# Key products of 25 more tiles moved from the edge stage's start into the feature loop of a graph layer

**Trace summary.** One profiled execution on the slowest core, in us unless ns is written; L12 is line 12 of the kernel. 1 busy time (PEld: TensorE's weight loads), 2 busy tenths in 40 slices (PEclk: granted clock), 3 DMA queues, 4 the chain that ended last, 5 costly groups with the idle time before them and its releaser, 6 DMA issues. The chain is left out here.

```text
span 1404.8 us, 24017 instructions
## 1 busy us (share of the span) xinstructions
PE 1058.9 (75%) x5817; PEld 787.9 (56%) x5817; DVE 1027.5 (73%) x2591; ACT 518.5 (37%) x1156; POOL 847.2 (60%) x891
## 2 busy tenths in 40 slices
PE   5898666675469788878888787977877797887782
PEld 4574444453346556656656566655556565665571
DVE  6765355454778788878888878888888888887557
ACT  3452431130134344334344344433433443343610
POOL 0441455463777777767777777777777777774000
PEclk9999887787679888889889889999999999899986
DMA  9425656453656656656666666665666666664105
GB/s 258 107 86 111 144 161 173 124 152 105 172 150 170 170 154 167 172 152 161 171 159 169 169 164 167 166 172 158 168 169 165 168 165 172 161 167 104 33 1 183
DMA packets 165874, 212.04 MB, mean 151 GB/s; under 512 B 49492, under 2 KB 131220, under 8 KB 165672
## 3 DMA queue, kind: packets, MB, share of 16 engines
q0 software_dynamic: 39984, 110.94, 32.0%
q1 hardware_dynamic: 117538, 97.15, 24.3%
q10 hardware_dynamic: 8306, 3.41, 1.1%
HBM read 165.93 MB, written 45.46 MB: 150 GB/s over the span
## 5 line engine op out<-in xcount | busy, mean ns | idle before, releaser
L753 POOL DMA_INDIRECT ring<-feat_d,idx x832 | 809.0, 972 | 340.4 <-issue 300.0
L1305 DVE TENSOR_TENSOR ring<-ring,bank 128x1024 f32<-128x1024 f32 x208 | 240.0, 1217 | 1.8 <-ACT bank L1511 1.8
L1753 PE MATMUL bank<-ring,hot 128*64 128x265 f32 x1664 | 209.9, 403 | 25.0 <-DVE ring L1305 25.0
L1788 PE MATMUL bank<-late,w_s 128*128 128x256 f32 x768 | 224.8, 452 | 3.5 <-ACT hT L1560 3.5
L1788 PEld LDWEIGHTS bank<-late,w_s 128*128 128x128 f32 x768 | 177.1, 234 | 36.5 <-ACT hT L1560 3.9
L1725 PE MATMUL bank<-w_s,hT 128*128 128x256 f32 x784 | 185.3, 391 | 0.8 <-ACT hT L1560 0.8
L1753 PEld LDWEIGHTS bank<-ring,hot 128*64 128x64 f32 x1664 | 120.1, 141 | 109.0 <-issue 35.9
L1704 PE MATMUL bank<-ident,lk 128*16 128x128 f32 x208 | 44.4, 356 | 178.4 <-DVE lk L1265 163.4
L1511 ACT ACTIVATE bank<-diff 128x64 f32<-128x64 f32 x52 | 11.8, 228 | 433.8 <-DVE diff L1289 401.7
L1725 PEld LDWEIGHTS bank<-w_s,hT 128*128 128x128 f32 x784 | 149.2, 195 | 21.6 <-ACT hT L1560 0.9
L1704 PEld LDWEIGHTS bank<-ident,lk 128*16 128x16 f32 x208 | 18.0, 105 | 195.6 <-DVE lk L1265 135.1
(11 more groups left out here) (271 smaller groups left out, 1632.7 us busy)
## 6 DMA issues: line engine op xcount, KB each, us to landing
parts_d<-zero SPq DMA_DIRECT2D x59, 265.0 KB
parts_d<-wout SPq DMA_DIRECT2D x208, 66.2 KB
lists<-dloc_d SPq DMA_DIRECT2D x104, 128.0 KB
ring<-feat_d,idx POOLq DMA_INDIRECT x832
parts<-parts_d SPq DMA_DIRECT2D x49, 265.0 KB
big<-in_x SPq DMA_DIRECT2D x7, 896.0 KB, 10.8
three<-in_x SPq DMA_DIRECT2D x49, 128.0 KB
out<-xnT SPq DMA_DIRECT2D x7, 896.0 KB, 4.2
```

The costliest lines, as they stand in the source:

```text
L753: pool.indirect_dma_start(out=ring[:, u * TI + q, 0:AW], out_offset=None, in_=feat_d, in_offset=bass.IndirectOffsetOnAxis(ap=idx[:, u, q:q ...
L1305: V.tensor_tensor(feats, feats, ex[:, g * TG:(g + 1) * TG, :].unsqueeze(3) .to_broadcast([P, TG, HEADS, HD]), ALU.mult).then_inc(S("scaled ...
L1753: mm = T.matmul(bank[2 + n][c * WIN:(c + 1) * WIN, 0:SW], hot[:, q, :], ring[:, u * TI + q, 0:SW], start=(j == 0), stop=(j == TG - 1))
L1788: mm = T.matmul(bank[6 + g][:, m % 2 * 2 * P:(m % 2 + 1) * 2 * P], w1_s[:, t, m * P:(m + 1) * P], xn2T[:, t, :], start=(t == 0), stop=(t = ...
```

**Old kernel.**

| | us |
|---|---|
| median of 3 runs | 1407.9 (1407.37 to 1408.62) |
| the profiled execution, time | 1406.96 |
| its span | 1404.8 |
| PE busy | 1058.9 (75%) |
| DVE busy | 1027.5 (73%) |
| POOL busy | 847.2 (60%) |
| ACT busy | 518.5 (37%) |
| mean granted TensorE clock | 0.867 |

**Computes.**

```python
xn = _layernorm(x)
h = (xn @ W).reshape(-1, H, DOUT)            # gnn: features that the edges gather
...
qkv = (x @ Wqkv).reshape(b, n, 3, h, d)      # mixer, x here is xn
q, k, v = (qkv[:, :, 0], qkv[:, :, 1], qkv[:, :, 2])
k = jax.nn.softmax(k, axis=1)                # over all nodes: needs the maximum of all keys
context = jnp.einsum('bnhd,bnhv->bhdv', k, v)
...
out = segment_sum(alpha[:, :, None] * h[src], dst)
```

**Modification.** EARLY is 48 in place of 23: tiles 23 to 47 have their key products, the copy of the keys and the running maximum in the feature loop, and only tile 48 has them in the third block.

```diff
     ROWS = NT * P + P
     XC = NT // 7
     CLEARED = 8
-    EARLY = 23
+    EARLY = NT - 1
```

**Estimate beforehand.** The prediction took the feature loop's tiles with keys as bound by TensorE and the edge loop as having no slack. 13 us added less 7 us regained made 6 us slower: 1413.5 us, range 1407 to 1421.

**After the run.** Run time went up by 0.67%.

| | before | after |
|---|---|---|
| median, measured side by side (us) | 1409.8 | 1420.1 |
| range of the runs (us) | 1406.9 to 1415.7 | 1414.2 to 1425.6 |
| profiled execution: time, span (us) | 1406.96, 1404.8 | 1410.17, 1408.4 |
| mean granted TensorE clock | 0.867 | 0.859 |

The ratio is 1.0067, 95% interval 1.0046 to 1.0088: 9.4 us slower (6.5 to 12.4).

The account below looks back on a forecast made before the run.

Parts of the forecast that it names:

- Step 1: Feature loop: a tile with key products takes 2.08 us and at full clock is bound by TensorE.
- Step 2: Feature loop: twenty-five tiles gain the keys, adding 13 us, between 9 us and 17 us.
- the lower bound: Feature loop: 25 x (2.08 - 1.74) = 9 us added if the slower pace hides every stall.
- Step 3: Feature loop: the slower pace hides part of the store stalls; VectorE waited twice, 7.1 us in all, for feat_d.
- Step 4: First gathers of the third block: of 25 us of TensorE products left out, only 7 us come back.
- Step 5: Edge loop: it has no slack, so an offset gained or lost before it carries to the end.
- The way to the other side: Feature loop grows under 5 us, emptier TensorE has better clock in first steps: about 1403 us; faster by over 0.2%, 0.12.
- some 3 us more if the key products ran at a clock of 0.84: Feature loop, against the forecast the other way: key products at clock 0.84 would cost some 3 us more.

**Why the direction was right and the loss larger than forecast.**

The change was forecast 6 us slower than before, as 13 us added in the feature loop less 7 us regained before the first scores; it measured 9.4 us slower (ratio 1.0067, 1.0046 to 1.0088) and in a second comparison 7.8 us.

**The main cause.** The key products went from a place where 18 of their 25 us lay beside gathers that take 20 us anyway, to a loop bound by TensorE, where they added 13 to 14 us. With the products in the loop and also repeated in the third block the kernel was 13.8 us slower than before (10.0 to 17.6); with the loop as before and the products left out of the third block it was 7.2 us faster (4.2 to 10.3). The difference, 6.6 us slower, is the change, and agrees with the 7.8 and 9.4 us measured for it. Both terms of the forecast, 13 and 7, lie inside these intervals. By the rows of the profiles the first is 13.4 us and the second 6.0 us at the scores of step 1: that is the part of the excess over 6 us that the profiles show. The clock was looked for on the wrong side.

**Step 1, the loop's bound: right.** It said that a tile with keys takes 2.08 us and is bound by TensorE. All added tiles between stalls ran at 2.08 us, with VectorE waiting some 0.9 us for TensorE in each.

**Step 2, the loop's cost, 13 us between 9 and 17: right in size, the lower bound misread.** In the first pair of profiles the last tile came 14.4 us later and the third block 12.4 us later, the rest being before's longer drain of stores (9.2 us from the last feature copy to the first gather, against 7.15 us). Over all profiles the third block starts at 155.7, 151.5 and 155.5 us with the loop of before, and at 168.1, 168.1, 167.9 and 166.4 us with that of the change: on the means 154.24 and 167.66, so 13.4 us. One execution of before was a poor base, as its start moves by 4 us by itself. The bound of 9 us took 1.74 us a tile for the tiles without keys, counted to 143.8 us, where TensorE ends its work on tile 48; VectorE's second store wait ends only at 146.54 us. From VectorE's copy of tile 23 to that of tile 48 it is 47.5 us, 1.90 us a tile, and the bound with every stall hidden is 25 x (2.08 - 1.90) = 4.5 us.

**Where the stalls seem to come from.** In each profile with the new loop ScalarE had one wait of 4.3 to 4.9 us for the store of hid_d, as it had one of 4.3 and 3.7 us in the two of before. Each time it is beside the store of 26 tiles' adst_d, 78 KB. Its issue and the end of ScalarE's wait, in the kernel before and in the changed one:

```profile
114.00 2.32 ACTq L631 DMA_DIRECT2D adst_d<-adst_p  x1
...
126.45 0.27 ACT L621 ACTIVATE hot<-bank 64x128 f32<-64x128 f32 x1 [4.31 <-DMA hid_d<-hot]
```
```profile
122.41 1.62 ACTq L631 DMA_DIRECT2D adst_d<-adst_p  x1
...
133.98 0.27 ACT L621 ACTIVATE hot<-bank 64x128 f32<-64x128 f32 x1 [4.92 <-DMA hid_d<-hot]
```

The store landed 12.5 and 11.7 us after its issue, at 126.5 and 134.1 us. In all eight profiles the wait ends within 0.5 us of that landing. The Trainium skill's page "DMA: Bandwidth & Descriptors", section Specifications, asks for at least 512 B per transfer for full rate. The trace agrees in kind: the view of DMA of the changed kernel in 120 to 140 us has

```profile
q10 hardware_dynamic: 3474, 0.72, 31.2%
q1 hardware_dynamic: 1424, 1.08, 28.0%
...
adst_d<-adst_p ACTq DMA_DIRECT2D x1, 78.0 KB, 11.7
```

(packets, MB, share of the 16 engines). The queue with the 24-byte rows of adst_d moved less and took more, and beside it the feature stores landed after 6.0 us (median of three), where the median from 100 to 170 us is 2.7. That this store causes the stall is argued from these rows; no run took it away.

**Step 3, "the slower pace hides the stores' waits in part": right, and a small part.** VectorE's 7.1 us of waits for feat_d vanished, but ScalarE's for hid_d stayed (8.5 us from 100 to 168 us, after 10.6), and its longest, 4.9 us, now held up the keys' copy behind it in each tile and with it VectorE (3.9 us) and TensorE. In the first profile of before the 25 tiles' 47.5 us are 13.0 more than 25 x 1.38; in the first of the changed kernel their 62.0 us are 10.0 more than 25 x 2.08. So this pair has 3.0 us of stalls hidden, and 25 x 0.70 - 3.0 = 14.5 us, which the last tile's 14.4 us confirms. The other profiles have 10.0 us of stalls (before) and 8.4 and 9.1 us (changed), so the hidden part is known to some 2 us only.

**Step 4, 7 us regained before the first scores: right there, less one step on.** From the first gather to the first use of gathered rows it took 28.6, 28.7 and 28.8 us in the three profiles with 26 tiles' products at the start of the third block, and 21.9 to 22.0 in the five with those of 13 tiles or of one: 6.7 us. With 13 of the tiles left there, their 14.5 us of products cost nothing. But from the first gather to the scores of step 1 it took 48.0 us on average in the first three and 42.0 in the other five: of the 6.7 us only 6.0 were left one step on. So the sum at step 1 is 13.4 - 6.0 = 7.4 us, not 6, and 7.4 lies in the intervals of both comparisons (6.5 to 12.4, 4.5 to 11.0).

**Step 5, an offset of the start carries to the end, as the edge loop has no slack: right only from step 22 on**, where all profiles keep theirs to some 0.3 us. Between steps 3 and 21 executions of one kernel part by up to 6 us, and the second profile of before, 4.0 us ahead at step 1, was 0.6 us ahead at step 22. Three profiles of the changed kernel end at +3.8, +9.9 and +7.8 us, two of before at 0 and -0.6. The means differ by about 7.4 us, nearer to the timed 7.8 and 9.4 than the first pair's 3.6 us of span.

**The way to the other side.** It let the loop grow by under 5 us, where it grew by 13.4, and gave an emptier TensorE a better clock in the first steps. The opposite came, in the view of windows of the changed kernel (PE, PEld, DVE, ACT, POOL busy, clock, DMA share, GB/s):

```profile
170.00:190.00 20.00, 0.37 (x8) 0.29 (x8) 2.48 (x7) 0.09 (x1) 15.13 (x17) 0.50 0.73 207
190.00:205.00 15.00, 8.48 (x50) 5.02 (x50) 8.29 (x14) 2.03 (x5) 11.52 (x12) 0.56 0.69 216
```

and in the kernel before:

```profile
155.00:182.00 27.00, 26.91 (x112) 19.37 (x112) 11.24 (x28) 15.61 (x27) 15.44 (x16) 0.94 0.59 160
182.00:200.00 18.00, 8.18 (x54) 5.15 (x54) 11.11 (x21) 2.39 (x6) 13.30 (x14) 0.72 0.65 204
```

TensorE stood idle from about 174.4 to 190.6 us, the granted clock was 0.50, the lower of its two levels (1.2 GHz), and the first work after it was slower. It is the likely reason for 0.4 of the 0.7 us that were gone again at step 1's scores: four transposes on the way to them, shown at the end, took that much longer. The rest is not fixed. In the five executions that shared these slow transposes it took 19.5 to 20.6 us from the first use of gathered rows to step 1's scores, in the other three 19.1 to 19.5.

The forecast also named some 3 us more if the key products ran at a clock of 0.84; from its own figures, 25 x 1.01 us at full clock divided by 0.84, it is 4.8 us more. It did not come: over the moved tiles (98.5 to 161 us) the granted clock was 0.97 in all three profiles of the changed kernel, against 0.93 and 0.95 over the same tiles before.

**What stays open.** What makes executions part by up to 6 us in steps 3 to 21, and so whether any of the 0.4 and 2.0 us between 7.4 at step 1 and the two timed losses is the change's own.

**What to carry to other kernels.**

Work beside a wait costs only what outlasts the wait: 13 tiles' products beside 20 us of gathers were free, 26 tiles' 26 us cost 6.7 us, while in a loop bound by the same engine 25 tiles cost 13.8 us, about 0.55 us each. Before moving work off a place, look how much of it sticks out past the slowest neighbour; the rest has nothing to give. And read a small change against more than one execution of the kernel before, as a stage with store waits can differ by 4 us from itself.

**What the runs showed of the hardware that was not expected.**

TensorE's clock after long idleness shows in four small transposes of the first scores. In the kernel before (2.93 us of idleness ahead of them, products before that) and in the changed one:
```profile
184.89 0.60 PE L1704 MATMUL bank<-ident,lk 128*16 128x128 f32 x4 [2.93 <-DVE lk L1265]
```
```profile
190.59 1.02 PE L1704 MATMUL bank<-ident,lk 128*16 128x128 f32 x4 [16.16 <-DVE lk L1265]
```
The four took 1.02 us in all five profiles where TensorE had stood idle for 8.7 us or more, and 0.60 and 0.61 us in the two of before. The Trainium skill, "TensorE: Matmul & The Clock Gate", section What's actually happening, has an idle array at 1.2 GHz and a busy one at 2.4 GHz; the windows above agree, with 0.50 granted after idleness. The clock in the stretch of the transposes, in the kernel before and the changed one:
```profile
184.80:185.60 0.80, 0.60 (x4) 0.28 (x4) 0.10 (x2) 0.00 (x0) 0.50 (x2) 1.00 0.19 73
```
```profile
190.50:191.70 1.20, 1.02 (x4) 0.38 (x4) 0.08 (x2) 0.00 (x0) 0.95 (x1) 0.50 0.40 111
```
The kernel with the products in the loop and again in the third block does not fit the plain picture: TensorE had the same 26 tiles' products and the same 2.93 us of idleness ahead of its transposes as in the kernel before, and they took 0.89 us at a mean clock of 0.60.
```profile
195.81 0.89 PE L1706 MATMUL bank<-ident,lk 128*16 128x128 f32 x4 [2.93 <-DVE lk L1267]
195.80:196.80 1.00, 0.89 (x4) 0.33 (x4) 0.07 (x1) 0.00 (x0) 0.69 (x2) 0.60 0.35 79
```
So the length of the idleness alone does not decide the clock here, and the runs leave open what else does.
